# Expert tiles of 128 rows in bodies of four, seams without a drain, an earlier first routing and x loaded in four parts

## The chip, the cores and the metric

One core of a Trainium2 chip runs the whole program. The metric is the time of one execution on the device in microseconds (us). The engines are PE (matrix products), DVE and ACT (vector and scalar work), POOL (here mostly indirect DMAs, whose row numbers lie in a tile) and SP (issues plain DMAs). Each runs its own program; they meet at semaphores.

## The reference

An eight-layer model on x of 8 batches of 512 tokens, 128 features each: 4,096 tokens. The layers that the change concerns are the two expert layers, the second and the fourth:

```python
x = x + attn_a(layernorm(x)); x = x + ffn(layernorm(x))
x = x + attn_b(layernorm(x)); x = x + ffn(layernorm(x))   # the same ffn, twice
...                                                       # four more layers
def ffn(x, gate_w, gate_b, w1, b1, w2, b2):               # E = 8 experts, hidden 512, K = 2
    scores = softmax(x @ gate_w + gate_b)
    topk_s, topk_i = top_k(scores, 2)
    wf = dispatch(topk_s, topk_i)                         # one weight per token and expert, 0 if not chosen
    out = zeros_like(x)
    for i in range(8):
        y = relu(x * wf[:, i:i+1] @ w1[i] + b1[i]) @ w2[i] + b2[i]
        out = where(wf[:, i:i+1] > 0, y, out)             # the later expert overwrites
    return out
```

Of a token's two experts only the one with the higher number leaves a result, so each token needs one expert.

## The kernel before

**The program** has five parts one after another: `gqa` (the first attention), `moe`, `infini` (the second attention), `moe` again, and `tail` (the last four layers). x stays on the chip. Each part is a block of five programs, one per engine; where a part ends the engines meet (`all_engine_barrier`), POOL clears the part's semaphores, and they meet again. POOL also drains at the end of a block. `start_counters` sets the next part's counters from SP.

**Start.** A first block loads a small piece of the weights and all of x (2,048 KB, one DMA) and waits for both; then `gqa` begins with its layer normalisation, in pairs of batches: `centers` and `variances` on PE, `squares` and `roots` on ACT, the product on DVE. The same steps (with `product` on DVE) open each expert layer, where a pair p of batches is 1,024 tokens.

**Routing** (expert layer): for each pair PE makes `gates(p)` (logits), DVE and ACT the choice of expert (`route(p)`, with `exponentials(p)` on ACT in the middle), PE turns the tokens (`tokens(p)`), DVE scales them (`scale_tokens(p)`) and numbers their places among the expert's tokens (`rows(p)`; PE's `ranks(p)` counts). POOL then scatters the 1,024 tokens, 128 with each of eight indirect DMAs, to `moe_in` in DRAM, where each expert has a region of its own. With all pairs through, DVE works out which tile of rows belongs to which expert, and where it starts.

**Loop over tiles.** A tile is R = 256 rows of one expert; with 4,096 tokens and 8 experts there are at most 16 + 8 = 24, and the loop runs over 12 bodies of two, u = 0 and 1, on all engines:
- SP loads the next two tiles from `moe_in` to `tile_in`, at an address that it reads from a table into a register (`value_load`).
- PE, per u: the up products, 4 chunks of 128 hidden units by 256 rows, out of `own` (the tile's expert's weights) and `xt` (its rows, turned); then it turns the next body's rows; then, per u, the down products, 8 of 128 columns each with accumulation in PSUM.
- ACT and DVE: bias and relu to `h`, chunks 0 and 1 on ACT, 2 and 3 on DVE.
- DVE reads the next two experts' offsets into registers (`expert_of`, a `value_load`) at the head of the body; then its relus, two copies to `xt`, the row ids (`ids_i`, which waits on `out_free` for POOL's stores to have landed; `keep_ids`); then, per u, the output addition to `tile_out` and a copy of the next expert's 1,156 columns into `own` (`stage`).
- POOL, per u, stores the two halves of `tile_out` to `moe_out` with indirect DMAs at `ids_i`.

Behind the loop SP waits for the stores and reads `moe_out` back for the next part, in eight DMAs.

Order is set by the code's order on each engine and by semaphores; nothing is rearranged. Names in the profile: `work` is the shared working memory in which `own`, `xt`, `h`, `tile_in` and most other tiles of the expert layer lie; `rs`, `xn`, `sq` are buffers for all parts. Lines: 2351 `stage`, 2348 `expert_of`, 2354 `keep_ids`, 2369 DVE's relu, 2373 copy to `xt`, 2376 `ids_i`, 2381 output addition, 2132 up, 2118 transposes, 2143 down, 2156 scatter, 2165 store, 2045 read-back, 2303 end of `rows`.

Of the kernel before, what the change touches and what calls it, by code (L numbers as in the profile page):

```python
# [31 lines left out]
def start_counters(sp, counters):  # L32
    for counter in counters:
        sp.sem_inc(counter, ONE)
# [112 lines left out]
def tail_layer(nc, s, ctx, done, tag):  # L147
# [123 lines left out]
    block = ctx.enter_context(nc.Block())  # L271
# [456 lines left out]
def gqa_layer(nc, s, ctx, done, tag):  # L728
# [100 lines left out]
    block = ctx.enter_context(nc.Block())  # L829

    @block.sync
    def _(sp):
        sp.dma_start(table, s.gqa_tables).then_inc(tables, 16)
        s.load_rest(sp)
        start_counters(sp, s.next_counters)
        sp.wait_ge(tables, ONE + 16)
# [61 lines left out]
    def _(pe):  # L898
# [9 lines left out]
        norm_pe(pe, s, done, first_operands, first_kept)  # L908
# [243 lines left out]
def infini_layer(nc, s, ctx, done, tag):  # L1152
# [129 lines left out]
    block = ctx.enter_context(nc.Block())  # L1282

    @block.sync
    def _(sp):
        start_counters(sp, s.next_counters)
# [375 lines left out]
    def _(pool):  # L1662
        def rope(u, n):
# [275 lines left out]
R = 256  # L1939
# [4 lines left out]
SPARE = 2 * R  # L1944
# [3 lines left out]
def moe_layer(nc, s, ctx, done, tag):  # L1948
# [29 lines left out]
    TILES = TILES_MOE + 2  # L1978
    experts = f32(E * EXPERT)
    own = f32(2 * EXPERT).rearrange("p (n c) -> p n c", n=2)  # L1980
    tile_in = f32(2 * 2 * ROW).rearrange("p (n m f) -> p n m f", n=2, m=2)
    xt = f32(2 * R).rearrange("p (n r) -> p n r", n=2)
    h = f32(2 * MC * R).rearrange("p (n c r) -> p n c r", n=2, c=MC)
    tile_out = f32(2 * R).rearrange("p (n r) -> p n r", n=2)
# [23 lines left out]
    cent_banks = lambda p: s.psum[:, 2 * (p % 2):2 * (p % 2) + 2, :]  # L2008
# [8 lines left out]
    block = ctx.enter_context(nc.Block())  # L2017
# [3 lines left out]
    def _(sp):  # L2021
        sp.dma_start(experts, s.expert_w).then_inc(weights_in, 16)
        start_counters(sp, s.next_counters)
# [7 lines left out]
        def load(at_row, u):  # L2031
            sp.dma_start(tile_in[:, u, :, :], moe_in[bass.ds(at_row, R), :].rearrange("(m p) f -> p m f", p=P)).then_inc(loaded[u], 16)

        for u in range(2):
            load(row_of(u), u)
        with sp.Fori(0, TILES_MOE // 2) as pair:
            t = pair * 2
            rows_next = [row_of(t + (u + 2)) for u in range(2)]
            for u in range(2):
                sp.wait_ge(ids_kept, ONE + pair + 1)  # L2040
                load(rows_next[u], u)
        for u in range(2):
            sp.wait_ge(stored[u], TILES_MOE // 2 * 32)
# [5 lines left out]
    def _(pe):  # L2049
        def centers(p):  # L2050
            if p > 1:
                pe.wait_ge(s.normed, ONE + done + 2 * (p - 1))
# [21 lines left out]
        def tokens(p):  # L2074
            if p < 2:
                pe.wait_ge(s.normed, ONE + done + 2 * p + 6)
            elif p == 2:
                pe.wait_ge(s.logged, ONE + first_pair + PAIRS)
            else:
                pe.wait_ge(tokens_scaled, ONE + 2)  # L2080
# [15 lines left out]
        variances(1)  # L2096
        centers(2)
        gates(0)
        centers(3)
        variances(2)  # L2100
        gates(1)
        variances(3)
        tokens(0)
        pe.wait_ge(constants, ONE + 2)
        ranks(0)
        gates(2)
        tokens(1)
        ranks(1)
        gates(3)
        tokens(2)  # L2110
        ranks(2)
        tokens(3)
# [8 lines left out]
        for u in range(2):  # L2121
            pe.wait_ge(loaded[u], ONE + 16)
            turn(u)
        with pe.Fori(0, TILES_MOE // 2) as pair:
            t = pair * 2
            for u in range(2):
                pe.wait_ge(xt_ready, ONE + t + (u + 1))
                pe.wait_ge(staged, ONE + t + (u + 1))
                pe.wait_ge(h_act, ONE + t * 2)
                pe.wait_ge(h_dve, ONE + t * 2)  # L2130
                for c in range(MC):
                    pe.matmul(s.bank(2 + 2 * u + c // 2)[:, c % 2 * R:(c % 2 + 1) * R], own[:, u, c * P:(c + 1) * P], xt[:, u, :],  # L2132
                              start=True, stop=True).then_inc(up_ready, 1)
            for u in range(2):
                pe.wait_ge(loaded[u], ONE + pair * 16 + 32)
                turn(u)
            for u in range(2):
                pe.wait_ge(out_ready, ONE + t)
                pe.wait_ge(h_act, ONE + t * 2 + (2 * u + 2))
                pe.wait_ge(h_dve, ONE + t * 2 + (2 * u + 2))  # L2140
                for m in range(2):
                    for c in range(MC):
                        mm = pe.matmul(s.bank(6 + u)[:, m * P:(m + 1) * P], h[:, u, c, m * P:(m + 1) * P],
                                       own[:, u, (MC + c) * P:(MC + c + 1) * P], start=c == 0, stop=c == MC - 1)
# [3 lines left out]
    def _(pool):  # L2148
        pool.wait_ge(s.zero_rows, 2 * 16 * ZERO_DMAS)
# [8 lines left out]
        with pool.Fori(0, TILES_MOE // 2) as pair:  # L2158
            t = pair * 2
            pool.wait_ge(ids_ready, ONE + pair + 1)  # L2160
            for u in range(2):
                pool.wait_ge(out_ready, ONE + t + (u + 1))
                pool.sem_inc(out_seen, 1)
                for m in range(2):
                    pool.indirect_dma_start(out=s.moe_out[:, :], out_offset=bass.IndirectOffsetOnAxis(ap=ids_i[:, u, m:m + 1], axis=0),  # L2165
                                            in_=tile_out[:, u, m * P:(m + 1) * P], in_offset=None).then_inc(stored[u], 16)
            for u in range(2):
                pool.wait_ge(stored[u], pair * 32 + 32)
# [3 lines left out]
    def _(act):  # L2172
# [21 lines left out]
        exponentials(0)  # L2194
        squares(3)
        roots(2)
        roots(3)
        exponentials(1)
        exponentials(2)
        exponentials(3)  # L2200
        with act.Fori(0, TILES_MOE // 2) as pair:
            t = pair * 2
            for u in range(2):
                act.wait_ge(down_ready, ONE + t)
                act.wait_ge(up_ready, ONE + t * MC + (u * MC + 2))
                for c in range(2):
# [439 lines left out]
```

## Time and profile before

| | before |
|---|---|
| median of 3 runs | 2086.5 us (2085.11 to 2087.34) |
| profiled execution, own time | 2085.59 us |
| its span | 2083.8 us |
| mean granted clock of PE, share of full | 0.927 |
| PE busy | 1733.6 us (83%) |
| DVE busy | 1488.4 us (71%) |
| ACT busy | 980.5 us (47%) |
| POOL busy | 873.4 us (42%) |
| indirect stores of the expert loops (POOL, line 2165) | 96, 1022 ns each |
| scatters (POOL, line 2156) | 64, 980 ns each |

Busy time is the time in which an engine executes; waits, register work and DMA issues don't count. The shares are means over the whole program, and the five parts have different limits, so they say little about any single stage. The first expert layer lies between 497.6 and 686.7 us of the span, the second between 1551.6 and 1736.3; the loop over tiles takes about 100 us in each.

### The profile page before, as it was taken

The numbers are of one execution on the slowest core, as the hardware profiler recorded it, in microseconds if no ns is written. First come the engines' busy times: TensorE is split into PE (matmuls) and PEld (weight loads), VectorE is DVE, ScalarE is ACT, GpSimd is POOL, SyncE is SP. The second block draws the span as 40 slices with busy tenths as digits, with TensorE's granted clock in tenths as the row PEclk, the third lists the DMA queues.
The fourth block names the chain that finished last, engine by engine and source line by source line (L and its number), as shares of the span: only waits on it lengthen the run. The fifth ranks groups of instructions, "written<-read, shape, count | busy, mean of one in ns | idle before, by whom it ended". The sixth has DMA issues, their size and how long they took to land. (4 is left out here: it accounts for less than half of the span.)

```text
span 2083.8 us, 64426 instructions
## 1 busy us (share of the span) xinstructions
PE 1733.6 (83%) x26892; PEld 1037.5 (50%) x26892; DVE 1488.4 (71%) x2794; ACT 980.5 (47%) x1689; POOL 873.4 (42%) x875
## 2 busy tenths in 40 slices
PE   6999999997298579888999899889874794889976
PEld 2222222222288247776777677767753782333432
DVE  3888888882655388888888788888727462687874
ACT  3688777875011344444444444444321122656653
POOL 1444444430645175556555555555505351112110
PEclk8899999999599679999999999999996896999998
DMA  5930000002122100000000000000021221000000
GB/s 212 417 156 1 1 2 1 2 1 92 43 63 60 42 7 19 19 19 10 20 20 15 19 19 19 8 19 19 19 88 46 57 68 47 1 0 6 10 11 16
DMA packets 55002, 88.28 MB, mean 42 GB/s; under 512 B 10064, under 2 KB 42192, under 8 KB 54224
## 3 DMA queue, kind: packets, MB, share of 16 engines
q1 hardware_dynamic: 49616, 73.90, 10.1%
q0 software_dynamic: 5120, 10.53, 1.6%
q8 instruction: 204, 3.34, 0.7%
q14 instruction: 62, 0.51, 0.1%
HBM read 27.47 MB, written 46.43 MB: 35 GB/s over the span
## 5 line engine op out<-in xcount | busy, mean ns | idle before, releaser
L1086 DVE TENSOR_REDUCE work<-psum 128x1 f32<-128x512 f32 x512 | 325.5, 685 | 68.5 <-PE psum L924 55.4
L1017 ACT ACTIVATE work<-psum 128x512 f32<-128x512 f32 x512 | 277.7, 597 | 91.3 <-PE psum L935 79.1
L924 PE MATMUL psum<-work 32*128 32x512 bf16 x1024 | 197.4, 394 | 13.2 <-POOL work L866 6.0
L935 PE MATMUL psum<-work 32*128 32x512 bf16 x1024 | 200.3, 384 | 9.4 <-ACT work L1017 9.4
L1557 ACT ACTIVATE work<-psum 128x512 f32<-128x512 f32 x128 | 76.5, 597 | 248.6 <-PE psum L1316 248.4
L1667 POOL TENSOR_TENSOR work<-work,w 128x512 f32<-128x512 f32 x128 | 139.5, 1090 | 111.6 <-DVE work L1752 106.0
L1316 PE MATMUL psum<-xn,w 128*128 128x256 f32 x512 | 148.8, 415 | 32.2 <-DVE work L1756 24.3
L1677 POOL TENSOR_TENSOR work<-work 64x512 f32<-64x512 f32 x128 | 162.6, 1270 | 18.6 <-PE psum L1338 10.5
L2165 POOL DMA_INDIRECT moe_out<-work x96 | 98.1, 1022 | 117.9 <-DVE work L2381 98.1
L947 PE MATMUL psum<-work 128*32 128x512 f32 x1024 | 137.2, 608 | 4.9 <-ACT work L1017 4.9
L924 PEld LDWEIGHTS psum<-work 32*128 32x128 bf16 x1024 | 44.9, 92 | 192.6 <-DVE work L1086 116.0
L2207 ACT ACTIVATE work<-psum,work 128x256 f32<-128x256 f32 x96 | 40.2, 470 | 202.0 <-PE psum L2132 202.0
L1685 POOL TENSOR_TENSOR rs<-rs,work 128x512 f32<-128x512 f32 x32 | 33.5, 1047 | 211.9 <-DVE work L1799 211.8
L2156 POOL DMA_INDIRECT moe_in<-work x64 | 62.7, 980 | 139.6 <-DVE work L2303 120.7
L1316 PEld LDWEIGHTS psum<-xn,w 128*128 128x128 f32 x512 | 90.1, 196 | 58.0 <-DVE work L1756 30.3
L1372 PE MATMUL psum<-work 128*32 128x128 f32 x3584 | 109.3, 274 | 5.5 <-DVE work L1846 4.7
L1372 PEld LDWEIGHTS psum<-work 128*32 128x32 f32 x3584 | 97.7, 110 | 15.6 <-DVE work L1846 7.2
L1389 PE MATMUL psum<-work 32*32 32x64 f32 x4096 | 74.9, 216 | 27.6 <-issue 21.5
L2132 PE MATMUL psum<-work 128*128 128x256 f32 x384 | 91.9, 394 | 5.3 <-DVE work L2351 2.7
L1752 DVE STREAM_SHUFFLE work<-psum 128x512 f32<-128x512 f32 x128 | 94.0, 734 | 0.0
L1672 POOL TENSOR_TENSOR work<-work 128x512 f32<-128x512 f32 x64 | 91.1, 1424 | 5.0
L1751 DVE TENSOR_TENSOR work<-psum,w 128x512 f32<-128x512 f32 x128 | 86.8, 678 | 8.5 <-POOL work L1677 3.4
(332 smaller groups left out, 3888.2 us busy)
## 6 DMA issues: line engine op xcount, KB each, us to landing
moe_in<-sq SPq DMA_DIRECT2D x64, 512.0 KB, 6.2
sq<-work SPq DMA_DIRECT2D x320, 32.0 KB, 1.9
work<-expert_w SPq DMA_DIRECT2D x2, 4624.0 KB, 13.6
work<-moe_in SPq DMA_DIRECT2D x52, 129.0 KB
rs<-moe_out SPq DMA_DIRECT2D x16, 256.0 KB, 4.1
w<-weights SPq DMA_DIRECT2D x1, 3440.0 KB, 11.5
x<-x_in SPq DMA_DIRECT2D x1, 2048.0 KB, 8.0
out<-x SPq DMA_DIRECT2D x8, 256.0 KB, 2.0
```

The costliest lines, as they stand in the source:

```text
L924: mm = pe.matmul(bank_of("max", n), qop[rows(r), Q % QBUF, part, qt * P:(qt + 1) * P], kop[rows(r), Q // KV % 2, part, :], start=part == 0 ...
L935: mm = pe.matmul(bank_of("exp", n), kop[rows(r), Q // KV % 2, part, kt * P:(kt + 1) * P], qop[rows(r), Q % QBUF, part, :], start=part == 0 ...
L947: mm = pe.matmul(pv[rows(i), :], vaug[:, Q // KV % 2, kt, i, :], E[:, kt % 2, i, :], start=kt == 0, stop=kt == TILES - 1)
L1017: act.activation(E[:, kt % 2, r, :], bank_of("exp", n), ACT.Exp).then_inc(exped, 1)
L1086: dve.tensor_reduce(mx[:, Q % 2, qt, r:r + 1], bank_of("max", n), AX.X, ALU.max).then_inc(maxed, 1)
L1316: mm = pe.matmul(s.psum[:, PR + n % 2, UT * k:UT * k + UT], w_of(KEY if n % 2 else QUERY, n // 2 * 2 + k), xa_of(u), start=True, stop=True)
L1372: mm = pe.matmul(s.psum[part(g), bank + st, a:a + P], skq[:, u % 2, z, 4 * j + g, tok(4 * st + 2 * c + i)], state[:, st, 4 * j + g, :], st ...
L1667: pool.tensor_tensor(both(rot[:, n % 2, :, :]), both(rot[:, n % 2, :, :]), sin, ALU.mult).then_inc(sin_ready, 1)
L1677: last = pool.tensor_tensor(kb[half(e), p % 2, :, e, :], ktmp[half(e), p % 2, :, :].rearrange("p c (t k) -> p (c t) k", k=SEG), rot[half(e ...
L1752: dve.stream_shuffle(rot[:, n % 2, :, :].rearrange("p c t -> p (c t)"), s.bank(PR + n % 2), SWAP).then_inc(rot_ready, 1)
L2132: pe.matmul(s.bank(2 + 2 * u + c // 2)[:, c % 2 * R:(c % 2 + 1) * R], own[:, u, c * P:(c + 1) * P], xt[:, u, :], start=True, stop=True).th ...
L2165: pool.indirect_dma_start(out=s.moe_out[:, :], out_offset=bass.IndirectOffsetOnAxis(ap=ids_i[:, u, m:m + 1], axis=0), in_=tile_out[:, u, m ...
```

## The change

- **Tiles.** R = 128, at most 32 + 8 = 40 tiles, in 10 bodies of four (u = 0, 1 and m = 0, 1). A body still has 512 rows. It has 16 up products of 128 columns in place of 8 of 256, four weight copies and four register loads on DVE in place of two each, four loads of 66 KB on SP in place of two of 129 KB, and 12 relus on ACT and 4 on DVE, all of 128 columns, in place of 4 and 4 of 256. The down products, output additions, copies to `xt` and POOL's stores keep their number and size. `own` holds four experts.
- **Seams.** Blocks end without POOL's drain, the two barriers around the clearing of semaphores go (one remains at the very end), and SP waits for a new semaphore `freed`, which POOL raises when it enters a part, before it sets the next part's counters.
- **Routing.** Pair 0's gates and tokens come before the centring of pair 2 on PE, its routing before pair 2's normalisation on DVE; ACT's order follows. Pair 2 now uses the PSUM banks of pair 1, pair 3 those of pair 0.
- **x** is loaded in four DMAs, each with its own semaphore, for which PE waits pair by pair.

```diff
-def start_counters(sp, counters):
+def start_counters(sp, counters, freed=None, count=0):
+    if count:
+        sp.wait_ge(freed, count)
...
-    block = ctx.enter_context(nc.Block())
+    block = ctx.enter_context(nc.Block(no_gpsimd_drain=True))
...
-R = 256
+R = 128
...
-    cent_banks = lambda p: s.psum[:, 2 * (p % 2):2 * (p % 2) + 2, :]
+    cent_banks = lambda p: s.psum[:, 2:4, :] if p in (1, 2) else s.psum[:, 0:2, :]
...
+            for m in range(2):
+                load(row_of(2 * u + m), u, m)
+        with sp.Fori(0, QUADS) as quad:
+            t = quad * 4
+            rows_next = [row_of(t + (n + 4)) for n in range(4)]
...
         for u in range(2):
-            pe.wait_ge(loaded[u], ONE + 16)
+            pe.wait_ge(loaded[u], ONE + 32)
             turn(u)
...
                 for c in range(MC):
-                    pe.matmul(s.bank(2 + 2 * u + c // 2)[:, c % 2 * R:(c % 2 + 1) * R], own[:, u, c * P:(c + 1) * P], xt[:, u, :],
-                              start=True, stop=True).then_inc(up_ready, 1)
+                    for m in range(2):
+                        pe.matmul(s.bank(2 + 2 * u + c // 2)[:, (c % 2 * 2 + m) * R:(c % 2 * 2 + m + 1) * R],
+                                  own[:, u, m, c * P:(c + 1) * P], xt[:, u, m, :], start=True, stop=True).then_inc(up_ready, 1)
...
+            for u, bank, chunks in ((0, 2, (0, 1)), (1, 4, (0, 1)), (1, 5, (2, 3))):
+                act.wait_ge(down_ready, ONE + quad * 2)
+                act.wait_ge(up_ready, ONE + quad * 16 + 4 * (bank - 1))
...
         product(0)
         product(1)
-        route(0)
-        product(2)
-        product(3)
-        scale_tokens(0)
-        rows(0)
-        for p in range(1, PAIRS):
+        for p in range(PAIRS):
             route(p)
+            if p == 1:
+                product(3)
             scale_tokens(p)
             rows(p)
+            if p == 0:
+                product(2)
...
-            experts_next = [expert_of(t + (u + 2)) for u in range(2)]
+            experts_next = [expert_of(t + (n + 4)) for n in range(4)]
+            dve.wait_ge(down_ready, ONE + quad * 2)
+            dve.wait_ge(up_ready, ONE + quad * 16 + 8)
+            for c in range(2, MC):
+                for m in range(2):
+                    dve.tensor_scalar(h[:, 0, c, m, :], s.bank(3)[:, (c % 2 * 2 + m) * R:(c % 2 * 2 + m + 1) * R],
+                                      own[:, 0, m, B1 + c:B1 + c + 1], 0.0, ALU.add, ALU.max).then_inc(h_dve, 1)
...
-                stage(experts_next[u], u)
+                for m in range(2):
+                    stage(experts_next[2 * u + m], u, m)
...
-                sp.dma_start(s.x[:, :], x_in).then_inc(s.loaded, 16)
+                for p in range(PAIRS):
+                    sp.dma_start(s.x[:, pair_of(p)], x_in[:, pair_of(p)]).then_inc(s.x_loaded[p], 16)
...
-                sp.wait_ge(s.loaded, 32)
+                sp.wait_ge(s.loaded, 16)
...
-            nc.all_engine_barrier()
             nc.clear_and_free_semaphores(counters)
-            nc.all_engine_barrier()
             counters = s.next_counters
+        nc.all_engine_barrier()
```

On DVE, the head of the loop's body before (`TENSOR_LOAD` is a register load of an expert's offset, `ISA` rows are register and semaphore work, the `TENSOR_SCALAR` rows are the relus):

```order
L2362 ISA
L2348 TENSOR_LOAD work
L2348 ISA x3
L2348 TENSOR_LOAD work
L2348 ISA x2
L2366 REGISTER_ALU
L2367 ISA [waits l1_down_ready]
L2369 TENSOR_SCALAR work<-psum,work 128x256 [waits l1_up_ready]
L2369 TENSOR_SCALAR work<-psum,work 128x256
```

The same place after the change:

```order
L2354 TENSOR_LOAD work
L2354 ISA x3
L2354 TENSOR_LOAD work
L2354 ISA x3
L2354 TENSOR_LOAD work
L2354 ISA x3
L2354 TENSOR_LOAD work
L2354 ISA x2
L2375 ISA
L2376 ISA [waits l1_down_ready]
L2379 TENSOR_SCALAR work<-psum,work 128x128 [waits l1_up_ready]
L2379 TENSOR_SCALAR work<-psum,work 128x128 x3
```

Four register loads stand ahead of the relus of u = 0 in place of two, and the relus of u = 1 are no longer DVE's.

On DVE, the end of the loop's body after the change (the `TENSOR_TENSOR` rows are output additions, the copies `stage`; before, one copy stood behind each addition):

```order
L2391 TENSOR_TENSOR work<-psum,work 128x256 [waits l1_down_ready]
L2357 ISA [waits l1_out_ready]
L2357 COPY work<-work 128x1156
L2357 ISA
L2357 COPY work<-work 128x1156
L2390 REGISTER_ALU
L2391 TENSOR_TENSOR work<-psum,work 128x256 [waits l1_down_ready]
```

Both copies for u = 0 now stand ahead of the addition of u = 1.

On PE, the opening of an expert layer's normalisation and routing before, from the second pair's variances on (2054 `centers`, 2062 `variances`, 2071 `gates`):

```order
L2062 MATMUL psum<-rs,w 128x512 [waits norm_logged,norm_squared]
L2062 MATMUL psum<-rs,w 128x512
L2054 MATMUL psum<-x,w 128x512 [waits norm_normed]
L2054 MATMUL psum<-x,w 128x512
L2071 MATMUL psum<-w,xn 128x8 [waits norm_normed]
L2071 MATMUL psum<-w,xn 128x8 x7
L2054 MATMUL psum<-x,w 128x512 [waits norm_normed]
L2054 MATMUL psum<-x,w 128x512
```

And after (2062 `centers`, 2070 `variances`, 2079 `gates`, 2090 `tokens`):

```order
L2070 MATMUL psum<-rs,w 128x512 [waits norm_logged,norm_squared]
L2070 MATMUL psum<-rs,w 128x512
L2079 MATMUL psum<-w,xn 128x8 [waits norm_normed]
L2079 MATMUL psum<-w,xn 128x8 x7
L2090 MATMUL psum<-w,xn 128x128 [waits norm_normed]
L2090 MATMUL psum<-w,xn 128x128 x7
L2062 MATMUL psum<-x,w 128x512 [waits norm_normed]
L2062 MATMUL psum<-x,w 128x512
```

The gates and tokens of pair 0 stand ahead of the centring of pair 2, and that centring waits for the normalisation of pair 1 instead of pair 0.

## Rows read from the trace of the kernel before

**Rows 1.** Windows over the loops: start:end us, busy by engine (x), clock, DMA, GB/s

```profile
575.20:676.90 101.70, 93.82 (x625) 86.00 (x624) 61.15 (x146) 20.13 (x48) 49.45 (x48) 0.99 0.22 62
1625.80:1726.90 101.10, 94.20 (x625) 86.23 (x624) 61.16 (x146) 20.11 (x48) 48.65 (x48) 0.97 0.22 62
```

**Rows 2.** Timeline of DVE in the first loop: start, us, operation [idle before, releaser]

```profile
582.64 0.42 DVE L2381 TENSOR_TENSOR work<-psum,work 128x256 f32<-128x256 f32 x1 [0.41 <-PE psum L2143]
...
654.78 0.43 DVE L2381 TENSOR_TENSOR work<-psum,work 128x256 f32<-128x256 f32 x1
655.34 0.76 DVE L2351 COPY work<-work 128x1156 f32 x1
656.24 0.42 DVE L2381 TENSOR_TENSOR work<-psum,work 128x256 f32<-128x256 f32 x1
656.79 0.76 DVE L2351 COPY work<-work 128x1156 f32 x1
658.73 0.88 DVE L2369 TENSOR_SCALAR work<-psum,work 128x256 f32<-128x256 f32 x2 [1.18 <-PE psum L2132]
...
662.37 0.16 DVE L2376 TENSOR_TENSOR work<-work,w 128x4 int32<-128x4 f32 x1 [0.50 <-POOLq L2169]
...
670.76 0.42 DVE L2381 TENSOR_TENSOR work<-psum,work 128x256 f32<-128x256 f32 x1
```

**Rows 3.** Timeline of PE and of POOL in the same lap

```profile
656.61 3.69 PE L2132 MATMUL psum<-work 128*128 128x256 f32 x16 [0.41 <-issue]
...
660.57 3.74 PE L2143 MATMUL psum<-work 128*128 128x128 f32 x32
...
656.00 0.95 POOL L2165 DMA_INDIRECT moe_out<-work  x1 [2.97 <-DVE work L2381]
...
659.96 0.96 POOL L2165 DMA_INDIRECT moe_out<-work  x1 [0.30 <-DMA moe_out<-work]
```

**Rows 4.** Register loads: DVE's queue at 575 and 657 us, and a copy beside

```profile
L2348 DVEq TENSOR_LOAD <-work x2: 305/314/323, 575.6 to 576.4; - x2
...
575.76 0.16 DVE L2354 COPY work<-work 128x4 f32<-128x4 f32 x1
...
L2348 DVEq TENSOR_LOAD <-work x2: 299/308/316, 657.2 to 657.9; - x2
```

**Rows 5.** First expert layer's exit: SP, PE, POOL's queue, and SP's waits (total)

```profile
678.28 4.92 SPq L2045 DMA_DIRECT2D rs<-moe_out  x8
...
686.71 1.94 PE L58 MATMUL psum<-w,rs 128*128 128x128 f32 x8 [14.51 <-PEq L2526]
...
L2521 POOLq DRAIN  x1: 6586/6586/6586, 678.5 to 678.5; - x1
...
SPq L2526 <- PEq L2526: 4.0, 5, 1.1
```

**Rows 6.** Start: SP's load of x, PE's first product, SP's counter increments

```profile
1.18 0.42 SPq L2483 DMA_DIRECT2D x<-x_in  x1
...
9.60 6.35 PE L71 MATMUL psum<-x,w 128*128 128x512 f32 x8 [9.60 <-PEq L2478]
...
L34 SPq EVENT_SEMAPHORE  x29: 17/17/17, 1.6 to 3.3; - x29
```

**Rows 7.** First layer's routing: POOL's scatters 1, 9 and one later; pair 1's cast

```profile
527.46 1.16 POOL L2156 DMA_INDIRECT moe_in<-work  x1 [55.66 <-DVE work L2303]
...
537.77 0.96 POOL L2156 DMA_INDIRECT moe_in<-work  x1 [0.30 <-issue]
...
559.38 1.49 POOL L2156 DMA_INDIRECT moe_in<-work  x1 [0.31 <-issue]
...
535.78 0.39 DVE L2303 CAST work<-work 128x8 int32<-128x8 f32 x1
```

**Rows 8.** First transposes of the loop on PE

```profile
573.35 0.66 PE L2118 MATMUL psum<-w,work 128*128 128x128 f32 x2 [21.44 <-DMA work<-moe_in]
574.70 0.69 PE L2118 MATMUL psum<-w,work 128*128 128x128 f32 x2 [0.69 <-DMA work<-moe_in]
```

More of the change, by code:

```diff
@@ L834, in _ @@
         s.load_rest(sp)
-        start_counters(sp, s.next_counters)
+        start_counters(sp, s.next_counters, s.freed, done // B)
         sp.wait_ge(tables, ONE + 16)
@@ L1281, in infini_layer @@
     yield counters
-    block = ctx.enter_context(nc.Block())
+    block = ctx.enter_context(nc.Block(no_gpsimd_drain=True))
     @block.sync
     def _(sp):
-        start_counters(sp, s.next_counters)
+        start_counters(sp, s.next_counters, s.freed, done // B)
         for u in range(UNITS):
@@ L1662, in _ @@
     def _(pool):
+        pool.sem_inc(s.freed, 1)
         def rope(u, n):
@@ L2022, in _ @@
         sp.dma_start(experts, s.expert_w).then_inc(weights_in, 16)
-        start_counters(sp, s.next_counters)
+        start_counters(sp, s.next_counters, s.freed, done // B)
         sp.wait_ge(weights_in, ONE + 16)
@@ L2029, in row_of, with load @@
             return sp.value_load(source[0:1, bass.ds(tile, 1)], min_val=0, max_val=E * N - R)
-        def load(at_row, u):
-            sp.dma_start(tile_in[:, u, :, :], moe_in[bass.ds(at_row, R), :].rearrange("(m p) f -> p m f", p=P)).then_inc(loaded[u], 16)
+        def load(at_row, u, m):
+            sp.dma_start(tile_in[:, u, m, :], moe_in[bass.ds(at_row, R), :]).then_inc(loaded[u], 16)
         for u in range(2):
[L2035 to L2038, printed above, removed]
+            for m in range(2):
[3 more added lines that the diff above has]
+            rows_next = [row_of(t + (n + 4)) for n in range(4)]
             for u in range(2):
-                sp.wait_ge(ids_kept, ONE + pair + 1)
-                load(rows_next[u], u)
+                for m in range(2):
+                    sp.wait_ge(ids_kept, ONE + quad + 1)
+                    load(rows_next[2 * u + m], u, m)
         for u in range(2):
-            sp.wait_ge(stored[u], TILES_MOE // 2 * 32)
+            sp.wait_ge(stored[u], QUADS * 32)
         for b in range(B):
@@ L2096, in _ @@
         variances(1)
+        gates(0)
+        tokens(0)
         centers(2)
-        gates(0)
-        centers(3)
+        gates(1)
         variances(2)
-        gates(1)
-        variances(3)
-        tokens(0)
         pe.wait_ge(constants, ONE + 2)
         ranks(0)
+        centers(3)
+        variances(3)
+        tokens(1)
         gates(2)
-        tokens(1)
         ranks(1)
+        tokens(2)
         gates(3)
-        tokens(2)
+        tokens(3)
         ranks(2)
-        tokens(3)
         ranks(3)
@@ L2148, in _ @@
     def _(pool):
+        pool.sem_inc(s.freed, 1)
         pool.wait_ge(s.zero_rows, 2 * 16 * ZERO_DMAS)
@@ L2194, in _ @@
         exponentials(0)
+        roots(2)
         squares(3)
-        roots(2)
+        exponentials(1)
         roots(3)
-        exponentials(1)
         exponentials(2)
         exponentials(3)
[L2201 to L2206, printed above, removed]
-                    act.activation(h[:, u, c, :], s.bank(2 + 2 * u)[:, c * R:(c + 1) * R], ACT.Relu,
-                                   bias=own[:, u, B1 + c:B1 + c + 1]).then_inc(h_act, 1)
+        with act.Fori(0, QUADS) as quad:
+            for u, bank, chunks in ((0, 2, (0, 1)), (1, 4, (0, 1)), (1, 5, (2, 3))):
+                act.wait_ge(down_ready, ONE + quad * 2)
+                act.wait_ge(up_ready, ONE + quad * 16 + 4 * (bank - 1))
+                for c in chunks:
+                    for m in range(2):
+                        act.activation(h[:, u, c, m, :], s.bank(bank)[:, (c % 2 * 2 + m) * R:(c % 2 * 2 + m + 1) * R], ACT.Relu,
+                                       bias=own[:, u, m, B1 + c:B1 + c + 1]).then_inc(h_act, 1)
     @block.vector
@@ L2470, in build @@
         s.stored = ctx.enter_context(nc.semaphore("stored"))
+        s.freed = ctx.enter_context(nc.semaphore("freed"))
+        s.x_loaded = [ctx.enter_context(nc.semaphore(f"x_loaded{p}")) for p in range(PAIRS)]
         s.read_back = [ctx.enter_context(nc.semaphore(f"read_back{b}")) for b in range(B)]
```

112 lines of the change are left out of this document (55 added, 57 removed).

## The prediction, made before the changed kernel was run

> **What bounds the kernel now.** First the windows over the loops of the two expert layers [rows 1]: each lasts about 101 us, PE is busy in 94 of it at nearly the full granted clock, and DVE in only 61. So PE looks like the bound there. The timeline by operation says what sets one lap [rows 2]: from the first output addition to the last lie 670.76 − 582.64 = 88.1 us, 11 laps of 8.01 us. On PE a lap is 3.69 of up products, some 0.44 of transposes and 3.74 of down products, with 0.2 to 0.4 between them [rows 3]: 8.0. POOL has a ring of the same length: the first output addition (654.78) lets the first indirect store go at 656.00, the fourth starts at 659.96, its landing frees the indices at 662.37, and the next first addition follows 0.3 later: 7.89. DVE has room: between the end of its weight copies (656.79 + 0.76) and its first relu at 658.73 it stands 1.18 us [rows 2]. The window of the second expert layer is 0.6 shorter [rows 1], so I count its 11 laps as 87.5 us.
>
> Outside the loops five places matter. Register loads on DVE's own queue [rows 4]; the exit of an expert layer [rows 5]; the start [rows 6]; routing and scattering [rows 7]; and the loop's first body [rows 8].
>
> **Start.** PE's first matmul starts at 9.60, behind the whole load of x, which was issued at 1.18 [rows 6]. Now the block waits only for the small weights, and PE for the first quarter of x. The issue of x took 0.42 on SP, so four end at about 3.0; its 29 counter increments take 1.7 (1.6 to 3.3), so SP is through at 4.7, and with 0.4 for the block's end PE starts near 5.15. A quarter of what was there by 9.2 should be there by then. Term: 5.15 − 9.60 = −4.4. If the first quarter lands only with the rest, it is 0. The later quarters are not wanted before PE has worked on the first, so I give nothing back.
>
> **Seams.** At the exit of an expert layer SP's eight read-back issues end at 678.28 + 4.92 = 683.20, but the next layer's first matmul starts at 686.71 [rows 5]. Between them stand POOL's drain (6.59 from 678.5, so until 685.1) and two barriers with the clear between. With the drain and both barriers gone only SP's last issue and the block's own end are left; with the 0.45 of the start's estimate the next layer goes at 683.65: −3.05, twice, −6.1. At the two other inner seams POOL has nothing to drain, and only the barriers and the clear go; the second barrier held SP for 4.0 us in five seams [rows 5], so −0.8 each, −1.6. Term: −7.7 (bounds: 0, and −11 with the first barrier's share on top). The new wait of SP for `freed` stands ahead of its counter increments; behind it on SP is only the wait for the row addresses, which come when routing is done, so it costs nothing while POOL enters the layer within that time; if POOL were late, the next part's counters would be.
>
> **Routing.** PE's gates and tokens of pair 0 are moved ahead of its third centring product, and DVE routes pair 0 before it normalises pair 2. The first scatter (527.46) waits for DVE, and they then leave at a pitch of 0.96 + 0.30 = 1.26 [rows 7], 32 of them, so an earlier first scatter is worth something only as long as POOL never starves. The ninth needs the rows of pair 1. Before, these were cast at 535.78 + 0.39 = 536.17, and the ninth went at 537.77, 1.6 later. So pair 0 may come earlier by any amount, but POOL gains no more than those 1.6 unless pair 1 comes earlier too. DVE's work ahead of pair 1 (both routes and products 0 to 3 but one) is hardly less. And the third centring now waits for pair 1's normalising, with everything behind it on PE (gates 1, variances 2) and ACT's squares of pair 2, which stand ahead of pair 0's exponential. I take −0.4 per layer; bounds 0 and −1.7. DVE's four first weight copies in place of two lie beside POOL's scatters, of which one took 1.49 instead of 0.96 beside a copy [rows 7]; two more such meetings at most +0.5 each, taken as +0.4 per layer. The two cancel: 0.
>
> **First body.** The first two loads of sorted rows let PE transpose at 573.35 and 574.70, 1.35 apart [rows 8]. Now four loads of half the bytes, each with a register load ahead of its issue, and the second transposes wait for the fourth. At one pitch each two more cost 2.7, at half a pitch each 1.35. I take 2.6, since the shape of the queue (register load, issue) is unchanged and only the bytes halve: +5.2 in two layers.
>
> **Laps.** Ten bodies of 512 rows in place of twelve: 9 laps between first and last addition instead of 11. PE's columns per body are the same (16 up products of 128 columns for 8 of 256; 32 products of 128 columns take 3.74 [rows 3], so the up stays near 3.7), as are POOL's four stores. ACT has twelve small relus for four; each took 0.42 at twice the size (20.13 over 48 [rows 1]), so twelve cost at most 5.0 a lap, covered. What grows is DVE: four weight copies instead of two, and four register loads instead of two, ahead of its relu. One lap from the first output addition (t = 0), by [rows 2] unless named:
> - Copies for u = 0: start 0.56 (655.34 − 654.78), two of 0.76: end 2.08. PE's up for u = 0 starts 0.5 later (656.10 to 656.61 [rows 3]), about 2.55, and, up and transposes done, is ready at 2.55 + 3.69 + 0.44 = 6.65.
> - Second addition 2.2, two copies for u = 1 from 2.75 to 4.2.
> - Register loads. DVE's queue runs ahead of its execution: the loads began at 575.6 while a copy that stands ahead of them in the program started only at 575.76, and at 657.2 while the copy of 656.79 to 657.55 ran [rows 2, 4]. So they start 0.4 after the next to last copy starts: 2.75 + 0.4 = 3.2.
> - Two loads set the relu off 658.73 − 657.2 = 1.53 later; a load more is 0.7 (657.2 to 657.9 [rows 4]). Four: 1.53 + 1.4 = 2.9. Relu at 6.1 to 6.2.
> - Four relus of 128 columns. Two of 256 took 0.88; by columns four are 0.88, by instructions 1.76. They are short operations read from PSUM, nearer the columns; I take 1.15: 7.35.
> - PE's down for u = 0 at 7.5 (PE idle since 6.65), half of 3.74 and a tenth: the next first addition at 9.45.
> POOL's ring would be 7.89 with its stores stretched by copies, 0.2 to 0.35 on each of four: 8.7 to 9.25; not the bound. Nine laps of 9.45 are 85.1 us, against 88.1 and 87.5: −3.1 and −2.5, −5.6 together.
>
> On those stretched stores the rows show 0.53 lost of a 0.76 copy (1.49 against 0.96 [rows 7]). The Trainium skill, "SBUF — State Buffer", section "SBUF: two separate sides", says that an fp32 copy within SBUF locks GpSimd out of a shared port until it ends, so that it cannot write descriptors meanwhile. This speaks against a change that doubles those copies: by it a lap could not fall under POOL's 9.25, which gives 2071.5 even with DVE's loads hidden; by the row alone, 2061.5.
>
> **Tail of the layer.** The last body's copies now stretch POOL's last stores, +1.0 per layer by the same row: +2.0.
>
> **Sum.** −4.4 − 7.7 + 0 + 5.2 − 5.6 + 2.0 = −10.5, against the profiled execution's own 2085.6 (span 2083.8 and 1.8 around it): 2075.1. That is 0.9 under the median of the runs, 2086.5, within their scatter. Forecast 2075.
>
> **Rivals.**
> 1. DVE's loads are shorter or hidden: then laps are bound by POOL and PE at about 8.7, 18 × 0.75 = 13.5 less: 2061.5. For it: the queue is shown to run ahead of copies. Against: a load is shown to take 0.7, and four of them stand before the relu. Chance 0.15.
> 2. The other side: the loads do not start until the last copy starts or ends. That moves the relu by 0.75 to 1.1; laps of 10.1 to 10.4 give 2087 to 2092. All other terms sum to −4.9, so the change loses its gain at 18 × L = 175.6 + 4.9, L = 10.03. For it: the load of 657.2 began only while the last copy already ran [rows 2, 4]. Against: the load of 575.6. Chance 0.17.
> 3. The seams do not shrink: with the barrier gone the next layer waits at once for the landing of the last read-backs, or POOL still has its work. +6: 2081. For it: the reads land 4 us after issue. Against: only the first two of eight are wanted at once. Chance 0.05.
> The forecast, laps of 9.2 to 9.8, spans 2070 to 2081 and has 0.60; 0.03 is left for a lower granted clock in a loop where PE now idles, which [rows 1] don't show.
>
> **How the numbers follow.** About 0.2%, 4.2 us, can be told from no change: under 2082.3 is faster, over 2090.7 slower. Forecast, rival 1 and rival 3 lie under: 0.80, and a little of rival 2: 0.81. Rival 2 is mostly within, 0.11 with the rest, and 0.08 slower. The range 2063 to 2086 holds the forecast, rival 3, most of rival 1 and the edge of rival 2; the likeliest's own range is 2070 to 2081.
>
> **What the new profile would show.** First matmul near 5.2. From SP's last read-back issue to PE's first matmul about 0.5 instead of 3.5. Nine laps of 9.2 to 9.8, with DVE's four loads starting 3.2 after the addition, the relu at about 6.2 and PE idle ahead of its down products. The first body 2.6 later than the last scatter had it, and that scatter where it was. Laps under 9 mean that the loads cost less; over 10, that they wait for the copies. A loop's window that is longer than 101 would make the forecast wrong in its largest uncertain term.

## The result, and the profile after

The changed kernel takes 2075.45 us (median of 7, 2072.53 to 2079.41) against 2085.43 for the kernel before, run beside it: ratio 0.9953, interval 0.9942 to 0.9964, some 9.8 us faster. The prediction said 2075.0. Its profiled execution took 2076.09 (span 2074.3). The sum came out; two of its terms did not, and they cancelled, which is luck. That is read from the stretches of the two traces, which add up to the difference of the spans:

| stretch | before | after | difference | predicted |
|---|---|---|---|---|
| to PE's first product | 9.60 | 5.22 | −4.4 | −4.4 |
| four inner seams | | | −6.7 | −7.7 |
| layer's start to last scatter, two layers | 69.8, 66.7 | 70.6, 69.5 | +3.6 | 0 |
| last scatter to first output addition | 15.2, 15.2 | 18.0, 17.4 | +4.9 | +5.2 |
| laps | 88.1, 87.2 | 84.3, 84.3 | −6.7 | −5.6 |
| last first addition to the read-back | 7.5, 7.5 | 7.4, 7.4 | −0.1 | +2.0 |
| the rest of the three other parts | | | −0.1 | 0 |

The last line is the sum of −2.0 in the first attention, +3.5 in the second and −1.6 in the tail, start and seams apart; the change touches nothing else in them. In these two profiles and the eleven of the experiments the second attention with its seam lasted 857 to 873 us. So one span against another says little below 10 us. A lap repeats much better: 9.36 to 9.39 in the kernels that leave it alone. The stretches ahead of the loop lie between: part of each goes with the moment at which PE's granted clock rises again after PE stood idle, as the paragraphs on routing and on the first body show.

**Start and seams.** Timelines of SP and PE at the start, then at the first expert layer's exit, of the changed kernel; they answer to [rows 6] and [rows 5].

```profile
1.18 1.84 SPq L2496 DMA_DIRECT2D x<-x_in  x4
...
5.22 5.62 PE L73 MATMUL psum<-x,w 128*128 128x512 f32 x8 [5.22 <-PEq L2490]
...
670.75 5.09 SPq L2051 DMA_DIRECT2D rs<-moe_out  x8
...
676.37 1.94 PE L60 MATMUL psum<-w,rs 128*128 128x128 f32 x8 [11.29 <-PEq L2534]
```

Four issues take 1.84, and PE starts at 5.22 (5.15 was worked out). At the exit PE starts 0.53 behind SP's last issue (670.75 + 5.09 = 675.84), before it was 3.5. In the second expert layer PE starts 2.4 behind the last issue instead of 5.3, but only 1.9 was gained, since the eight issues themselves took longer (5.71 instead of 4.74):

```profile
1722.22 5.71 SPq L2051 DMA_DIRECT2D rs<-moe_out  x8
```

**Routing.** POOL's first, eighth and ninth scatter in the changed kernel, and what ACT and DVE did ahead of the ninth; they answer to [rows 7]. The last row is ACT's squares of pair 2 in the kernel before.

```profile
518.53 1.16 POOL L2164 DMA_INDIRECT moe_in<-work  x1 [53.09 <-DVE work L2310]
...
527.58 0.96 POOL L2164 DMA_INDIRECT moe_in<-work  x1 [0.30 <-issue]
531.36 0.96 POOL L2164 DMA_INDIRECT moe_in<-work  x1 [2.83 <-DVE work L2310]
...
507.95 1.02 ACT L2184 ACTIVATE rs<-psum 128x1024 f32<-128x1024 f32 x1 [4.92 <-PE psum L2062]
508.87 0.25 ACT L2194 ACTIVATE work<-work 128x64 f32<-128x64 f32 x1
...
526.99 1.23 DVE L2231 TENSOR_TENSOR xn<-psum,rs 128x1024 f32<-128x1024 f32 x1 [0.52 <-ACT rs L2190]
...
511.40 1.02 ACT L2177 ACTIVATE rs<-psum 128x1024 f32<-128x1024 f32 x1 [0.16 <-PE psum L2054]
```

The first scatter comes 28.05 us after the layer's start (490.48), 1.75 sooner than before; but POOL then stands 2.83 ahead of the ninth, which waits for pair 1's rows (line 2310). On ACT pair 0's exponential (line 2194) ran only behind the squares of pair 2, for which ACT had waited 4.92. The kernel before has those squares ahead of that exponential too, but there ACT waited 0.16 for them: what is new is that the centring of pair 2 comes later. On DVE the normalisation of pair 3 (526.99), for which DVE had to wait 0.52, stood ahead of pair 1's rows.

The +3.6 understates the loss. The first layer's eight first centring products took 6.38 us before and 5.34 after, at a mean granted clock of 0.57 and 0.68, that is, mostly at the lower of its two levels; in the second layer both kernels took 3.67 at 1.00. Without these products the stretch is 1.8 and 2.8 longer, 4.6 in all.

**First body.** PE's first transposes and up products in the changed kernel; they answer to [rows 8]. The last row is the up products of the first body in the kernel before.

```profile
567.94 0.66 PE L2124 MATMUL psum<-w,work 128*128 128x128 f32 x2 [21.09 <-DMA work<-moe_in]
569.90 0.69 PE L2124 MATMUL psum<-w,work 128*128 128x128 f32 x2 [1.30 <-DMA work<-moe_in]
570.40 6.38 PE L2139 MATMUL psum<-work 128*128 128x128 f32 x32
...
575.22 5.16 PE L2132 MATMUL psum<-work 128*128 128x256 f32 x16
```

The up products start 9.33 behind the last scatter (570.40 − 561.07), before 7.74 (575.22 − 567.48): 1.6 later, and 1.4 in the second layer. The rest of the +4.9 is their length: 6.38 and 6.25 at a mean granted clock of 0.58 and 0.59, before 5.16 and 5.52 at 0.71 and 0.66. In all four loops PE had stood idle for 21 us ahead of its first transposes, and the clock rose to the higher of its two levels only while these products ran. With the loads of the kernel before, in the kernels of experiments 5 and 6, they took 5.3 to 6.4 as well. So about 3.0 of the +4.9 belong to the loads; the other 1.9 go mainly with the clock.

**Laps.** DVE, then PE, then POOL in a lap of the changed kernel, then DVE's register loads in it; they answer to [rows 2 to 4].

```profile
625.91 0.42 DVE L2391 TENSOR_TENSOR work<-psum,work 128x256 f32<-128x256 f32 x1 [1.27 <-PE psum L2150]
626.47 1.45 DVE L2357 COPY work<-work 128x1156 f32 x2
627.84 0.41 DVE L2391 TENSOR_TENSOR work<-psum,work 128x256 f32<-128x256 f32 x1
628.38 1.53 DVE L2357 COPY work<-work 128x1156 f32 x2
631.93 1.13 DVE L2379 TENSOR_SCALAR work<-psum,work 128x128 f32<-128x128 f32 x4 [2.02 <-PE psum L2139]
...
635.27 0.42 DVE L2391 TENSOR_TENSOR work<-psum,work 128x256 f32<-128x256 f32 x1 [1.27 <-PE psum L2150]
...
628.33 3.83 PE L2139 MATMUL psum<-work 128*128 128x128 f32 x32 [0.66 <-DVE work L2357]
632.00 0.60 PE L2124 MATMUL psum<-w,work 128*128 128x128 f32 x4
633.21 3.03 PE L2150 MATMUL psum<-work 128*128 128x128 f32 x25 [0.61 <-DVE work L2379]
...
627.13 0.96 POOL L2172 DMA_INDIRECT moe_out<-work  x1 [4.47 <-DVE work L2391]
628.39 0.96 POOL L2172 DMA_INDIRECT moe_out<-work  x1 [0.30 <-DVE work L2391]
629.65 1.08 POOL L2172 DMA_INDIRECT moe_out<-work  x1 [0.30 <-issue]
...
L2354 DVEq TENSOR_LOAD <-work x4: 299/307/358, 628.9 to 631.1; - x4
```

The lap is 635.27 − 625.91 = 9.36 (9.45 was worked out). The loads begin 0.5 behind the first copy for u = 1, ahead of the second, and the relu follows the fourth by 0.8, at 6.0 (6.1 to 6.2). PE is through with its transposes at 632.6 and waits 0.61 for the relu. The profile puts DVE's 2.02 down to PE's up products, which came last by semaphore but had been there for 1.7 (u = 0's eight take 1.9 from 628.33); what DVE's queue was doing was the loads. POOL's stores are hardly longer than before.

### The profile page after: what moved, and what is told of

It is laid out like the page before. It is cut to its first block and busy times, and to the rows that moved or that the text cites. A ratio compares the mean times of both kernels' runs of the same rounds, so it can differ in the third digit from the quotient of the medians.

```text
span 2074.3 us, 64946 instructions
## 1 busy us (share of the span) xinstructions
PE 1713.4 (83%) x27004; PEld 1020.8 (49%) x27004; DVE 1489.0 (72%) x2790; ACT 1006.6 (49%) x1833; POOL 855.9 (41%) x859
## 5 line engine op out<-in xcount | busy, mean ns | idle before, releaser
L2214 ACT ACTIVATE work<-psum,work 128x128 f32<-128x128 f32 x240 | 66.4, 378 | 173.7 <-PE psum L2139 173.7
L2172 POOL DMA_INDIRECT moe_out<-work x80 | 79.1, 988 | 135.1 <-DVE work L2391 122.9
L2139 PE MATMUL psum<-work 128*128 128x128 f32 x640 | 81.9, 289 | 10.5 <-DVE work L2357 10.5
```

## The experiments

Ratios are to the kernel before, run beside each, with their 95% interval. The changed kernel was not run beside them and is compared through its own ratio, 0.9953. The intervals are 5 to 12 us wide, too wide for the smaller forecasts, which the stretches decide; by ratio most kernels of experiments 1 to 8 gain 1 to 6 us more than their stretches show, and why stays open. Two theories stand against each other for the lap: the four register loads set it (mine), or the weight copies and POOL's ring of stores do.

**1. Register loads behind the relus.**

```diff
-            experts_next = [expert_of(t + (n + 4)) for n in range(4)]
...
                     dve.tensor_scalar(h[:, 0, c, m, :], ..., ALU.add, ALU.max).then_inc(h_dve, 1)
+            experts_next = [expert_of(t + (n + 4)) for n in range(4)]
```

> The changed kernel with one edit: DVE's four register loads of the next experts' offsets stand behind its relus instead of ahead of them. Theory (the four loads set the relu, and through it the lap of 9.36 us): PE's down products follow its transposes without the idle 0.6 us and the relu comes near 5.6 after the first output addition instead of near 7.2; then the lap falls to the length of PE's own work plus the wait for two weight copies, 8.6 to 8.9, 9 laps save 4 to 7 us per layer, and the program takes 2062 to 2067 us. Rival (the lap is set by the weight copies and POOL's ring of stores, the loads lie beside them): the lap stays at 9.2 to 9.4 and the program at 2074 to 2076.

Measured: 2060.4 us, ratio 0.9865 (0.9842 to 0.9887); laps of 8.48 and 8.40, 8.0 and 8.7 us less per layer, more than the theory's 4 to 7. In the lap of this kernel (PE, DVE):

```profile
627.93 3.83 PE L2139 MATMUL psum<-work 128*128 128x128 f32 x32 [0.71 <-DVE work L2357]
631.60 0.60 PE L2124 MATMUL psum<-w,work 128*128 128x128 f32 x4
632.04 3.74 PE L2150 MATMUL psum<-work 128*128 128x128 f32 x32
...
630.02 1.13 DVE L2378 TENSOR_SCALAR work<-psum,work 128x128 f32<-128x128 f32 x4 [0.54 <-PE psum L2139]
```

The relu comes 4.5 behind the addition of 625.48 (5.6 was expected), and the down products follow the transposes at once. The loads set the lap; that is shown. The down products start 0.44 behind the transposes' start (631.60 to 632.04), before it was 1.21 (632.00 to 633.21): 0.77 of the 0.9 that a lap lost. What is left of PE's idle time is the wait for the weight copies.

**2. Another order of routing.**

```diff
-        squares(2)
         exponentials(0)
+        squares(2)
         roots(2)
-        squares(3)
         exponentials(1)
+        squares(3)
         roots(3)
...
             route(p)
-            if p == 1:
-                product(3)
             scale_tokens(p)
             rows(p)
-            if p == 0:
-                product(2)
+            if p < 2:
+                product(p + 2)
```

> The changed kernel with another order in the routing: ACT's exponential of pair 0 ahead of the squares of pair 2, that of pair 1 ahead of the squares of pair 3, and DVE's normalisation of pair 3 behind the rows of pair 1. Theory (POOL starved for 2.8 us at its ninth scatter in the changed kernel because these three steps stood ahead of pair 1's rows): first scatter about 3 us earlier in the layer (25 instead of 28 us after the layer's start), a gap ahead of the ninth scatter under 1 us, last scatter 3 to 5 us earlier per layer, program 2065 to 2069 us. Rival (pair 1 is late because PE's products run at the lower of its two clocks while it waits, and any order pays that): first scatter earlier, but the gap ahead of the ninth grows by as much, the last scatter moves less than 1 us, program 2073 to 2076.

Measured: 2063.14, ratio 0.9891 (0.9863 to 0.9919). First scatter 24.4 and 22.5 us after the layer's start, last 65.1 and 62.9 instead of 70.6 and 69.5. POOL's eighth and ninth scatter of this kernel:

```profile
522.97 0.96 POOL L2164 DMA_INDIRECT moe_in<-work  x1 [0.30 <-issue]
524.46 0.96 POOL L2164 DMA_INDIRECT moe_in<-work  x1 [0.53 <-DVE work L2310]
```

The gap is 0.53 instead of 2.83, and the last scatter gains 5.5 and 6.6, more than forecast. The rival fell: PE's lower clock does not eat up the gain. It is part of what the bad order cost: PE's centring of pair 3, behind waits of 2.94 and 1.35, took 3.78 at a granted clock of 0.50 in the changed kernel, and 1.98 at 1.00 in this one.

**3. ACT's order alone** (the first half of that diff).

> The changed kernel with only ACT's order mended (exponentials of pairs 0 and 1 ahead of the squares of pairs 2 and 3); DVE still normalises pair 3 ahead of pair 1's rows. It tells apart which of the mended kernel's steps starved POOL at its ninth scatter. If ACT's queue: first scatter as in the mended kernel (22.5 to 24.4 us after the layer's start), ninth within 1 us of it as there (33 to 35). If DVE's normalisation of pair 3: first scatter as early, but the ninth 1.5 to 3 us later than there, and the last scatter with it.

Measured: 2061.37, ratio 0.9891 (0.987 to 0.9912). First scatter at 24.2 and 22.4, ninth at 36.0 and 35.0, against 34.9 and 33.1 in the mended kernel and 40.9 and 39.1 in the changed one. So ACT's queue holds 4 to 5 us of the ninth's lateness, DVE's normalisation of pair 3 the other 1.1 and 1.9. In the program's time the second cannot be told apart.

**4. The routing order of before, all else changed** (the four edits of the change to PE's, ACT's and DVE's order and the banks taken back).

> The changed kernel with the routing order of the kernel before on PE, ACT and DVE (and its PSUM banks); tiles, seams and x stay changed. Theory (the new order costs 0.8 us in the first expert layer and 2.8 in the second, as the two traces differ from the layer's start to the last scatter): program 3 to 4 us faster than the changed kernel, 2071 to 2073. Rival (the prediction's own step, a gain of 0.4 per layer by the new order, and the difference in the traces is chance of one execution): 2075.5 to 2077.

Measured: 2067.16, ratio 0.9907 (0.9889 to 0.9925), whose interval lies under that of the changed kernel; the time is below the theory's 2071 to 2073. Start to last scatter: 67.1 and 67.6, 3.5 and 2.0 less than with the new order, or 1.9 in each without the eight first centring products (3.67 in both layers here). The new order as written is a loss. Experiment 2 shows that the idea is a gain once ACT and DVE follow it.

**5. Seams alone on the kernel before** (the blocks, barriers and `freed` of the change's diff).

> The kernel before with the seams part alone: no drain of POOL, no barriers around the clearing of semaphores, the wait for freed. Prediction's term: -7.7, so 2077.5 to 2078 beside a median of 2085.4 for the kernel before. By the seams of the changed kernel's trace: -0.8 after the first attention, -2.8 and -1.9 after the expert layers, about -1.2 after the second attention, 0 to -0.3 at the end: -6.7 to -7, 2078 to 2079. Rival (the seams shrink, but the next layer then waits for the landing of the read-back): -2 to -4, 2081 to 2083.

Measured: 2074.75, ratio 0.994 (0.9921 to 0.9959), 8.6 to 16.5 us. The expert layers' exits gave 3.0 and 2.7 (read-back to next PE product 5.4 and 7.4, from 8.4 and 10.0); the rival fell. More than about 7 is not found in the seams' own stretches. In its profile the rest lies where the edit does nothing: 2.5 in the first attention, 1.5 in the second and 1.2 in the first layer's eight first centring products (5.13 instead of 6.38). Whether the edit has a part in that stays open.

**6. x in four parts alone on the kernel before** (the change's edits to the first block).

> The kernel before with x loaded in four parts and nothing else. Prediction's term: PE starts at 5.2 instead of 9.6 and gives nothing back: -4.4, ratio 0.9979. The changed kernel's trace had 2.0 us more between PE's first product and its attention. Theory (that further gain is chance of one execution, since the kernel with the seams alone, which loads x in one part, shows it too): -4.4. Rival (the early start really shortens the first normalisation): -6.4, ratio 0.9969.

Measured: 2079.22, ratio 0.9973 (0.9959 to 0.9986), 2.9 to 8.5 us, which holds both values. The trace decides: PE starts at 5.33, and from there to the third pair's variance products it takes 16.3, with the seams alone (x in one part) 16.1, with the tiles alone (also one part) 16.9, in the kernel before 18.7. In the kernel before PE's granted clock was 0.68 from 20 to 25 us; with the seams alone it was 1.00. So the 2.0 do not come from the four loads; a like fall of the clock, 0.68 from 15 to 20 us, stands in the profile of experiment 1, which has x in four parts.

**7. Tiles alone on the kernel before** (the changed kernel with the other three parts taken back).

> The kernel before with the tiles part alone (128 rows, ten bodies of four); seams, routing order and x as before. Prediction's terms: first body +5.2, laps -5.6, stores of the last body +2.0, together +1.6: 1 to 2 us slower than the kernel before. By the changed kernel's trace: last scatter to first output addition +2.8 and +2.1, laps of 9.37 in place of 8.0 give -3.8 and -2.9, nothing at the layer's end: -1 to -2 us, inside what these runs can tell; the profile's stretches are to decide: 9 laps in 84.3 us, 7.4 us from the last first addition to the read-back as before (prediction: 8.4).

Measured: 2080.87, ratio 0.9978 (0.9964 to 0.9991), 1.9 to 7.5 us faster. Last scatter to first addition 17.2 and 17.4, nine laps 84.3 and 84.5, end of the layer 7.4. The stretches give −2.4, at the edge of the interval; the prediction's +1.6 for this part fell, because of its +2.0 at the end and the laps.

**8. First row addresses read ahead.**

```diff
-        sp.wait_ge(scattered, 16 * TOK)
...
+        rows_first = [row_of(n) for n in range(4)]
+        sp.wait_ge(scattered, 16 * TOK)
         for u in range(2):
             for m in range(2):
-                load(row_of(2 * u + m), u, m)
+                load(rows_first[2 * u + m], u, m)
```

> The changed kernel with one edit: SP reads the first four row addresses into registers ahead of its wait for the last scatter, not between the four loads. Theory (the first body comes later because four register loads of about 0.75 us each stand between SP's issues): last scatter to first output addition shrinks from 17.4 to 18.0 us to about 15, 2.3 to 3 us per layer, program 4.5 to 6 us under the changed kernel's 2075.5: 2069 to 2071. Rival (the loads' landing or DVE's copies set the first body): no change in that stretch, 2075.

Measured: 2067.32, ratio 0.9911 (0.9888 to 0.9933), somewhat under the theory; last scatter to first addition 14.9 and 14.4 instead of 18.0 and 17.4, and 2.7 and 2.3 of this by the start of the up products. PE's transposes for u = 0 and 1 now run as one piece, and the up products follow:

```profile
568.12 1.46 PE L2125 MATMUL psum<-w,work 128*128 128x128 f32 x4 [19.27 <-DMA work<-moe_in]
```

So the up products came late by the register loads between SP's issues, as this theory priced them.

**9. The three edits of 1, 2 and 8 together.**

> The changed kernel with three edits: register loads of DVE behind its relus, the routing's order mended, SP's first row addresses read ahead. If the three causes are separate, their gains add: by the profiles' stretches -8.3 per layer for the laps (9.37 to 8.45), -5.5 and -6.6 for the routing, -2.5 per layer for the first body: -33 in all, about 2042. If they share a limit (POOL's scatters and stores, or PE's clock falling as it idles), less: 2050 or more.

Measured: 2042.0, ratio 0.9786 (0.9764 to 0.9808). The gains add.

**10. Up products of u = 0 by tiles.**

```diff
-                pe.wait_ge(staged, ONE + t + (2 * u + 2))
+                pe.wait_ge(staged, ONE + t + (1, 4)[u])
...
+                        if u == 0 and (c, m) == (0, 1):
+                            pe.wait_ge(staged, ONE + t + 2)
```

Between the two, the products of u = 0 run over the chunks of one tile and then of the other, and ACT's counts follow.

> The kernel with the three edits and a fourth: PE's up products of u = 0 take both of the body's first tiles one after the other and wait only for the first weight copy, where they waited for two. Theory (in the lap of 8.4 PE's only idle time is 0.6 us ahead of its up products, for the second copy): lap 7.85 to 7.95, where PE's own work and POOL's ring of stores (7.9) bound it together; 4.5 us less per layer than with three edits, about 2033. Rival (POOL's ring takes over at once): lap 8.2 to 8.4, no gain.

Measured: 2039.89, ratio 0.9777 (0.9757 to 0.9796), lap 8.36, in the rival's range, but not by its cause: POOL stood 3.50 us of this lap waiting for DVE's additions. PE started u = 0 without a wait and then waited for the copies of u = 1, as its rows in this kernel have it:

```profile
606.09 2.05 PE L2141 MATMUL psum<-work 128*128 128x128 f32 x16
608.49 2.05 PE L2141 MATMUL psum<-work 128*128 128x128 f32 x16 [0.35 <-DVE work L2357]
```

**11. Both u by tiles.**

```diff
-                pe.wait_ge(staged, ONE + t + (1, 4)[u])
+                pe.wait_ge(staged, ONE + t + 2 * u + 1)
...
+                        if (c, m) == (0, 1):
+                            pe.wait_ge(staged, ONE + t + 2 * u + 2)
```

> The kernel with the four edits, where PE's up products of u = 1 too now take one tile after the other and wait for one copy only. Theory (in the lap of 8.36 PE's wait had moved from the second copy of u = 0 to that of u = 1): PE runs through, lap 7.95 to 8.05, 3 to 3.5 us less per layer, 2033 to 2035. Rival (POOL's ring or the copies' sum bounds a lap near 8.3): no gain, 2038 to 2041.

Measured: 2026.83 us (2022.12 to 2033.87), ratio 0.9725 (0.9703 to 0.9747), lap 7.80, less than the theory's 7.95 to 8.05, and 5.1 and 5.0 us less per layer instead of 3 to 3.5: some 57 us under the kernel before, the best version found. PE has no idle time left in the lap:

```profile
599.74 3.62 PE L2141 MATMUL psum<-work 128*128 128x128 f32 x31
603.20 0.60 PE L2125 MATMUL psum<-w,work 128*128 128x128 f32 x4
603.63 3.74 PE L2152 MATMUL psum<-work 128*128 128x128 f32 x32
607.32 3.83 PE L2141 MATMUL psum<-work 128*128 128x128 f32 x32
...
565.00:640.00 75.00, 73.55 (x643) 72.12 (x641) 55.55 (x136) 31.03 (x113) 37.29 (x38) 1.00 0.23 64
```

The last row is a window of this loop: PE is busy in 73.55 of 75.00 us.

## Why the prediction was right, and where it was not

- **Start** (−4.4): right in size and cause; the kernel with this part alone starts at 5.33.
- **Seams** (−7.7): mechanism right, −6.7 in the stretches. The first exit gave 2.8 of 3.05. The second gave 1.9, since SP's issues took 5.71 instead of 4.74 us. The two other seams gave 0.8 and 1.2 of 0.8 each. Rival 3 (the next layer waits for the read-back's landing) did not come.
- **Routing** (0): wrong, +3.6 in the trace and 5.5 against the old order in the same surroundings; 4.6 and 3.8 without the first centring products, whose length goes with the clock. The step that failed reads "POOL gains no more than those 1.6 unless pair 1 comes earlier too" with bounds 0 and −1.7: no loss was allowed. I had seen that the third centring now waits and that ACT's squares hold pair 0's exponential, but priced that by DVE's work alone ("hardly less"), and did not ask whether pair 1's rows could come *later*. Two queued steps made them later once that centring was late: ACT's squares ahead of the exponentials, and DVE's normalisation of pair 3, which waits for ACT, ahead of pair 1's rows.
- **Copies beside the scatters** (+0.4 per layer): 0 and about +0.9 from ninth to last scatter.
- **First body** (+5.2): +4.9, near by luck. The register loads between the issues were the right cause, as experiment 8 shows, but they made the up products only 1.6 and 1.4 later: nearer to the half pitch (1.35) that the prediction named than to the 2.6 that it took. The other 1.9 are first up products that ran longer at the lower clock, which no term held.
- **Laps** (−5.6): −6.7. The chain held to some 0.2 us in its links: relu at 6.0, lap 9.36 for 9.45. Experiment 1 shows that the loads bind. Rival 1's lap of 8.7 needed the loads hidden; it did not come here, and was passed when they were moved; rival 2 (loads behind the last copy) fell with the loads at 628.9 and the last copy still ahead.
- **Layer's end** (+2.0): wrong, −0.1. The step "The last body's copies now stretch POOL's last stores" took one scatter's 0.53 for every store beside a copy.

So −10.5 came true as about −9.8 (−9.5 in the spans) by luck: an unforeseen loss of 3.6 in the routing and 1.0 too little in the seams stand against 2.1 at the layer's end and 1.1 in the laps. The likeliest case, laps of 9.2 to 9.8, was the one that came.

The rule of the Trainium skill ("SBUF — State Buffer", section "SBUF: two separate sides": an fp32 copy within SBUF locks GpSimd out until it ends) agrees with the traces in one thing: a DMA that POOL begins inside such a copy ends later by about the rest of that copy. In the changed kernel's second layer a scatter began 0.07 behind a copy's start and took 1.53 instead of 0.96; the copies that followed without a break added next to nothing (DVE, then POOL):

```profile
1606.15 0.76 DVE L2357 COPY work<-work 128x1156 f32 x1 [0.62 <-issue]
1607.26 2.23 DVE L2357 COPY work<-work 128x1156 f32 x3 [0.35 <-issue]
...
1605.76 1.27 POOL L2164 DMA_INDIRECT moe_in<-work  x1 [0.30 <-issue]
1607.33 1.53 POOL L2164 DMA_INDIRECT moe_in<-work  x1 [0.30 <-issue]
```

In the loop the store of 629.65 began 0.26 ahead of the end of the copies (628.38 + 1.53) and took 1.08; that of 628.39 began 0.01 behind a copy's start and took 0.96. Nor need the copy begin first: the scatter of 1605.76 took 1.27 with a copy that began 0.39 behind it. So the loss goes by phase, not by the number of copies: with twice the copies one store in four lost 0.12. The floor of 9.25 that I worked out from the rule does not hold; with the same copies and stores the lap came down to 7.80.

## What to carry to other kernels

Where a loop's body is made larger to save bodies, count what grows with the tiles inside it, register loads and small waits above all: at 0.7 us each they set the lap here without showing as busy time of any engine, and moving them behind the work that waits cost nothing. When one step is moved ahead on one engine, walk through each other engine's queue that feeds the *second* item: an earlier first scatter was worth nothing, a loss even, until ACT's and DVE's order followed it. And test a forecast by stretches, not by its sum: wrong terms cancelled here, and only the stretches showed it. Cut the stretches at the places where PE's granted clock changes, too: a term that came out right (the first body) was two effects of which one had been priced.

## What the runs showed of the hardware beyond that

- DVE's and SP's register loads take about 0.3 us each and come about 0.7 apart with what belongs to them; DVE's queue starts them while a copy ahead of them still waits for its turn (628.9, before the second copy for u = 1).
- The second attention, which no edit touches but for its seams, took 857 to 873 us in thirteen profiles; the shortest had the highest mean granted clock of PE in this stretch (0.978), the longest the lowest (0.957). At the program's start the granted clock from 20 to 25 us was 0.68 in one execution and 1.00 in others over the same work.
